# Shared expert's units between the router's operations, first-choice rows added on POOL, zero fills behind the load of x

**Trace summary.** How to read it: one execution, slowest core, us unless ns; L and a number is a source line. 1 busy time by engine, 2 the same in 40 slices (tenths; PEclk the granted TensorE clock), 3 DMA queues, 4 the chain that set the end, 5 groups by cost and what they waited for, 6 DMA issues and landing times.

```text
span 2151.1 us, 33789 instructions
## 1 busy us (share of the span) xinstructions
PE 1786.2 (83%) x10700; PEld 1520.8 (71%) x10700; DVE 1200.9 (56%) x2633; ACT 961.3 (45%) x2799; POOL 1101.9 (51%) x820
## 2 busy tenths in 40 slices
PE   2995899977948999996399994975999999549996
PEld 2895788967846777775288883754777777448886
DVE  5546787766465777776233326035677777523333
ACT  1342445532426777775033324052776776313332
POOL 7625554458045555644678722113555544486932
PEclk9998999988979999998599996986999999769998
DMA  7241000013320000010344422000000001134522
GB/s 226 94 140 54 1 26 11 21 46 105 116 57 13 25 13 12 17 39 28 102 160 152 155 62 59 0 1 8 25 13 12 24 5 40 59 124 133 184 69 74
DMA packets 111636, 134.98 MB, mean 63 GB/s; under 512 B 20112, under 2 KB 97424, under 8 KB 111248
## 3 DMA queue, kind: packets, MB, share of 16 engines
q1 hardware_dynamic: 86128, 98.35, 14.5%
q10 hardware_dynamic: 19232, 18.09, 2.5%
q0 software_dynamic: 6144, 16.79, 2.5%
HBM read 105.67 MB, written 27.53 MB: 62 GB/s over the span
## 4 chain that ended last, share of the span: by engine, by line
PE 56%; DVE 19%; ACT 13%; issue 6%; POOL 3%; DMA 1%; ACTq 1%; DVEq 0%; SPq 0%; POOLq 0%
PE psum L76 17%; PE psum L78 15%; PE psum L77 15%; ACT d2a_pr L1283 3%; ACT d1a_pr L1283 3%; PE psum L1523 2%; DVE d1a_pT_lo L1371 2%; DVE d2a_pT_lo L1371 2%; POOL scattered L436 2%; DVE x L462 1%; DVE stats L174 1%; PE psum L1159 1%; DVE d2a_kT_lo L1327 1%; DVE d1a_kT_lo L1327 1%; ACT d2a_kT_hi L1255 1%
## 5 line engine op out<-in xcount | busy, mean ns | idle before, releaser
L1039 POOL TENSOR_TENSOR d2a_pr<-d2a_pr,d2a_col 128x512 f32<-128x512 f32 x64 | 93.9, 1468 | 156.0 <-DVE d2a_col L1396 156.0
L1039 POOL TENSOR_TENSOR d1a_pr<-d1a_pr,d1a_col 128x512 f32<-128x512 f32 x64 | 93.9, 1467 | 154.4 <-DVE d1a_col L1396 154.4
L233 PE MATMUL psum<-ident,xn 128*128 128x128 f32 x128 | 31.4, 426 | 124.4 <-DVE xn L192 67.5
L1283 ACT ACTIVATE d1a_pr<-psum,d1a_col 128x128 f32<-128x128 f32 (+1 forms) x256 | 104.1, 419 | 36.4 <-DVE d1a_col L1377 35.6
L1283 ACT ACTIVATE d2a_pr<-psum,d2a_col 128x128 f32<-128x128 f32 (+1 forms) x256 | 104.1, 419 | 36.4 <-DVE d2a_col L1377 35.6
L233 PEld LDWEIGHTS psum<-ident,xn 128*128 128x128 f32 x128 | 23.6, 214 | 130.8 <-ACT xn L214 57.6
L1628 DVE TENSOR_TENSOR d1m_hf<-psum,d1m_relu 128x512 f32<-128x512 f32 x46 | 31.8, 692 | 149.0 <-ACT d1m_relu L1574 149.0
L1628 DVE TENSOR_TENSOR d2m_hf<-psum,d2m_relu 128x512 f32<-128x512 f32 x46 | 31.8, 692 | 148.7 <-ACT d2m_relu L1574 148.7
L1488 POOL TENSOR_TENSOR d2m_wts_lo<-raw,d2m_wts_hi 128x2048 fp32r<-128x2048 f32 x24 | 110.4, 4599 | 1.9
L1488 POOL TENSOR_TENSOR d1m_wts_lo<-raw,d1m_wts_hi 128x2048 fp32r<-128x2048 f32 x24 | 110.4, 4598 | 1.9
L1039 POOL TENSOR_TENSOR a_pr<-a_pr,a_col 128x512 f32<-128x512 f32 (+1 forms) x32 | 46.9, 1467 | 114.2 <-DVE a_col L1396 114.2
(11 more groups left out here) (545 smaller groups left out, 7231.1 us busy)
## 6 DMA issues: line engine op xcount, KB each, us to landing
raw<-in_L_ffn_w SPq DMA_DIRECT2D x48, 1024.0 KB
s_xg<-scattered SPq DMA_DIRECT2D x46, 128.0 KB, 2.3
mixed<-s_y SPq DMA_DIRECT2D x46, 128.0 KB, 1.7
raw<-in_L_ffn_wq SPq DMA_DIRECT2D x16, 256.0 KB, 2.9
raw<-in_L_ffn_wo SPq DMA_DIRECT2D x16, 256.0 KB, 2.7
d1m_xg<-scattered ACTq DMA_DIRECT2D x23, 128.0 KB, 2.1
mixed<-d1m_y ACTq DMA_DIRECT2D x23, 128.0 KB, 1.7
d2m_xg<-scattered ACTq DMA_DIRECT2D x23, 128.0 KB, 2.1
```

The costliest lines, as they stand in the source:

```text
L233: i = c.nc.tensor.transpose(c.psum[:, t // 2, at:at + P], self.rows[:, t, k * P:(k + 1) * P], c.ident[:, :])
L1039: gp.tensor_tensor(p, p, self.col[:, u % self.SLOTS, 3, :].unsqueeze(2).broadcast_to([P, HG, k]), ALU.mult).then_inc(self.p_ready, 1)
L1283: i = a.activation(self.pr[:, slot, h, 0:k], scores[:, h, :], ACT.Exp, scale=self.scale if self.rope else 1.0, bias=self.col[:, slot, 1, h ...
```

**Old kernel.**

- median of 3 runs: 2150.99 us (2147.43 to 2152.15)
- profiled execution: 2153.64 us, span 2151.1 us
- TensorE (PE): 1786.2 us busy, 83%
- VectorE (DVE): 1200.9 us, 56%
- GpSimd (POOL): 1101.9 us, 51%
- ScalarE (ACT): 961.3 us, 45%
- mean granted TensorE clock: 0.921
- chain that ended last: PE 56%, DVE 19%, ACT 13%, issue 6%, POOL 3%, DMA 1%

**Computes.**

```
x = x + 0.5 * ffn0(layernorm(x))            # s1: 8 experts + shared expert, SwiGLU
x = x + attn0(layernorm(x))                 # a0: windowed attention, 16 heads, rope
x = x + 0.5 * ffn0(layernorm(x))            # s2
x = x + 0.5 * decoder(layernorm(x))         # d1: attention, then 8 ReLU experts (d1m)
x = x + gated_recurrence(layernorm(x))      # rg
x = x + 0.5 * decoder(layernorm(x))         # d2: the same weights as d1 (d2m)
```

```
def ffn0(x):                                # tokens [1024, 256]
    probs = softmax(x @ Wr)                 # 8 experts
    weights, selected = top_k(probs, 2)     # not normalized
    moe = sum over the 2 chosen e of weights * swiglu(x, Wg[e], Wu[e], Wd[e])   # F = 176
    shared = sigmoid(x @ Wsg) * swiglu(x, Sg, Su, Sd)                           # F = 704
    return moe + shared

def swiglu(x, wg, wu, wd):
    return silu(x @ wg) * (x @ wu) @ wd

def moe(h):                                 # in the decoder; top 2 of 8, normalized weights
    return sum over the 2 chosen e of w_e * ((relu(h @ w1[e]) * (h @ w3[e])) @ w2[e])   # F = 1024
```

**Patch.**

1. Router, SwiGLU stages: VectorE calls `meanwhile` at seven places of its chain instead of one; each call does `hidden` of the next unit and `low` of the one before. TensorE counts after the fourth unit's `up` (`COUNT_AT = 3`) instead of the first, and no longer waits for the slots there. The router's PSUM banks move from 4 and 5 to 6 and 7.
2. End of a SwiGLU stage: VectorE adds the first-choice rows ahead of the last late unit, the second-choice rows behind it, and takes the shared expert's last sum out of PSUM after both.
3. End of a ReLU stage: POOL multiplies the first-choice rows by their shares and adds them to x after its gathers, two operations over 8 tiles each; VectorE adds the second-choice rows. POOL, and the load of the recurrence's weights on SP, wait for all stores to `mixed`.
4. Start: the zero fills of `scattered` and `mixed` wait until x has landed.

```diff
--- before.py
+++ after.py
@@ -249,7 +249,7 @@
 
 
 
-    LOGITS_BANK, COUNT_BANK = 4, 5
+    LOGITS_BANK, COUNT_BANK = 6, 7
     PITCH = 16
 
     def __init__(self, core, name, cols, norm, split, weight_split, shared):
@@ -314,7 +314,8 @@
             s.activation(self.gate[:, 0, :], self.sums[:, :, E], ACT.Exp, scale=-1.0)
         s.activation(self.ex[:, :, :], self.lg[:, :, :], ACT.Exp).then_inc(self.exp_ready.sem, 1)
 
-    def vector(self, dve, owner, meanwhile=None):
+    def vector(self, dve, owner, meanwhile=lambda: None):
+
         c, v = self.core, self.core.nc.vector
         steps = c.steps_taken
 
@@ -341,21 +342,24 @@
         if self.shared:
             v.tensor_scalar(self.gate[:, 0, :], self.gate[:, 2, :], 0.5, None, ALU.mult).then_inc(self.gate_ready.sem, 1)
         settled(v.tensor_tensor(self.probs[:, :, :], self.ex[:, :, :], inv.unsqueeze(2).broadcast_to(wide), ALU.mult))
+        if self.shared:
+            dve.wait_ge(*self.gate_ready(1))
+        meanwhile()
         other = self.probs[:, :, :].unsqueeze(2).broadcast_to([P, NT, E, E])
         own = self.probs[:, :, :].unsqueeze(3).broadcast_to([P, NT, E, E])
         v.tensor_tensor(self.above[:, :, :, :], other, own, ALU.is_gt)
         settled(v.tensor_tensor(self.tied[:, :, :, :], other, own, ALU.is_equal))
+        meanwhile()
         settled(v.tensor_tensor(self.tied[:, :, :, :], self.tied[:, :, :, :],
                                 c.earlier[:, :, :].unsqueeze(1).broadcast_to([P, NT, E, E]), ALU.mult))
         settled(v.tensor_tensor(self.above[:, :, :, :], self.above[:, :, :, :], self.tied[:, :, :, :], ALU.add))
+        meanwhile()
         settled(v.reduce_sum(self.lg[:, :, :], self.above[:, :, :, :], AX.X))
         v.tensor_scalar(self.chosen[:, :, :], self.lg[:, :, :], TOPK - 0.5, None,
                         ALU.is_lt).then_inc(self.chosen_ready.sem, 1)
         for j in range(TOPK):
             v.tensor_scalar(self.is_nth[:, j, :, :], self.lg[:, :, :], float(j), None, ALU.is_equal)
-        if meanwhile:
-            dve.wait_ge(*self.gate_ready(1))
-            meanwhile()
+        meanwhile()
 
         rank, counts = self.counts()
         held, begins, ends = (self.tiles[:, j, :] for j in range(3))
@@ -415,10 +422,9 @@
         self.y_stored = [t(f"y{k}", 16 * ((STEPS + 1 - k) // 2)) for k in range(2)]
         self.marked, self.marks = t("marked", self.MARKS), 0
         self.fetched = [t(f"fetched{j}", 16 * NT) for j in range(TOPK)]
-        self.added = t("added", TOPK * NT)
+        self.added = t("added", self.FIRST_ADDS + NT)
         self.xT_ready, self.xT_hi, self.xT_split = t("xT", STEPS), t("xT_hi", STEPS), t("xT_split", STEPS)
         self.y_ready = t("y", STEPS)
-        self.ready = self.added(TOPK * NT)
 
     def after(self, pool, tally, value, high):
 
@@ -449,18 +455,14 @@
                     self.back[j][:, t, :], None, self.mixed,
                     bass.IndirectOffsetOnAxis(ap=self.router.slots[:, j, t:t + 1], axis=0)).then_inc(self.fetched[j].sem, 16)
 
-    def add_results(self, dve):
+    def add_results(self, dve, j):
         c, v = self.core, self.core.nc.vector
-        dve.wait_ge(*self.router.share_ready(1))
-        for k in range(2):
-            dve.wait_ge(*self.y_stored[k](16 * ((STEPS + 1 - k) // 2)))
-        for j in range(TOPK):
-            dve.wait_ge(*self.fetched[j](16 * NT))
-            for t in range(NT):
-                if j:
-                    dve.wait_ge(*self.added(t + 1))
-                v.scalar_tensor_tensor(c.x[:, t, :], self.back[j][:, t, :], self.router.share[:, j, t:t + 1],
-                                       c.x[:, t, :], ALU.mult, ALU.add).then_inc(self.added.sem, 1)
+        dve.wait_ge(*self.fetched[j](16 * NT))
+        for t in range(NT):
+            if j:
+                dve.wait_ge(*self.added(min(t + 1, self.FIRST_ADDS)))
+            v.scalar_tensor_tensor(c.x[:, t, :], self.back[j][:, t, :], self.router.share[:, j, t:t + 1],
+                                   c.x[:, t, :], ALU.mult, ALU.add).then_inc(self.added.sem, 1)
 
 
 class SwigluMixture(Dispatch):
@@ -475,8 +477,10 @@
     UP_BANK, HT_BANK, ACC_BANK = 0, 2, 4
     XT_BANK, HT2_BANK, Y_BANK = 2, 4, 6
     EARLY, LATE_TILES = 5, 2
+    COUNT_AT = 3
     DEPTH = 4
     MARKS = 2
+    FIRST_ADDS = NT
 
     def __init__(self, core, name, w, norm, prev, scattered, mixed):
         self.core, self.w, self.norm, self.prev, self.follow = core, w, norm, prev, None
@@ -499,6 +503,7 @@
         self.up_ready, self.silu_ready, self.h_ready = t("up", 2 * n), t("silu", 2 * n), t("h", 2 * n)
         self.hT_ready, self.hi_ready, self.hT_split = t("hT", n), t("hi", n), t("hT_split", n)
         self.down_done, self.taken = t("down", n), t("taken", NT // 2)
+        self.ready = self.taken(NT // 2)
         self.xg_ready = [t(f"xg{j}", 16 * len(range(j, STEPS, self.DEPTH))) for j in range(self.DEPTH)]
         self.up2_ready, self.silu2_ready, self.h2_ready = ts("up", STEPS), ts("relu", STEPS), ts("h", STEPS)
         self.hT2_ready, self.hi2_ready, self.hT2_split = ts("hT", STEPS), ts("hT_hi", STEPS), ts("hT_split", STEPS)
@@ -576,6 +581,8 @@
             g.tensor_tensor(wa.lo, a, f32(wa.hi), ALU.subtract)
             g.tensor_tensor(wd.lo, d, f32(wd.hi), ALU.subtract).then_inc(self.split_done.sem, 1)
         self.gather(pool)
+        for k in range(2):
+            pool.wait_ge(*self.y_stored[k](16 * ((STEPS + 1 - k) // 2)))
 
     def plan(self, v, settled, expert, last):
         settled(v.tensor_scalar(expert[:, :], expert[:, :], float(E - 1), None, ALU.min))
@@ -619,9 +626,8 @@
             for j in range(len(units) + 2):
                 if j < len(units):
                     up(units[j])
-                if counting and j == 0:
+                if counting and j == self.COUNT_AT:
                     self.router.count(pe)
-                    pe.wait_ge(*self.router.slots_ready(1))
                 if 1 <= j <= len(units):
                     turn(units[j - 1])
                 if j >= 2:
@@ -774,8 +780,8 @@
             r.then_inc(self.hT_split.sem, 1)
 
         def shared(units, done=0):
-            for j in range(len(units) + 1):
-                if done <= j < len(units):
+            for j in range(done, len(units) + 1):
+                if j < len(units):
                     hidden(units[j])
                 if j >= 1:
                     low(units[j - 1])
@@ -804,8 +810,17 @@
             v.tensor_tensor(to, src, f32(self.turned_hidden(self.hT.hi, s)[0]), ALU.subtract).then_inc(self.hT2_split.sem, 1)
 
         early = (NT - self.LATE_TILES) // 2
-        self.router.vector(dve, self, lambda: hidden(self.units[0][0]))
-        shared(self.units[0], 1)
+        begun = [0]
+
+        def meanwhile():
+            j = begun[0]
+            hidden(self.units[0][j])
+            if j:
+                low(self.units[0][j - 1])
+            begun[0] += 1
+
+        self.router.vector(dve, self, meanwhile)
+        shared(self.units[0], begun[0])
         take(range(early), len(self.units[0]))
         for s in range(-2, STEPS):
             if s + 2 < STEPS:
@@ -814,10 +829,16 @@
                 hidden2(s + 1)
             if 0 <= s < STEPS:
                 low2(s)
-        shared(self.units[1])
+        late = self.units[1]
+        shared(late[:3])
+        dve.wait_ge(*self.router.share_ready(1))
+        self.add_results(dve, 0)
+        shared(late[3:])
+        for k in range(2):
+            dve.wait_ge(*self.y_stored[k](16 * ((STEPS + 1 - k) // 2)))
+        self.add_results(dve, 1)
+        dve.wait_ge(*self.added(TOPK * NT))
         take(range(early, NT // 2), self.PAIRS * NT)
-        dve.wait_ge(*self.taken(NT // 2))
-        self.add_results(dve)
 
 
 class Attention:
@@ -1423,6 +1444,7 @@
     HF = F1 // 2
     NH = HF // P
     MARKS = 2 * (E - 2) + 2
+    FIRST_ADDS = 1
 
     def __init__(self, core, name, w, norm, prev, h, scattered, mixed):
         self.core, self.w, self.norm, self.prev, self.hres, self.follow = core, w, norm, prev, h, None
@@ -1444,8 +1466,10 @@
         self.up_ready, self.relu_ready, self.h_ready = (t(n, 2 * STEPS) for n in ("up", "relu", "h"))
         self.hT_ready, self.hT_hi, self.hT_split = (t(n, 2 * STEPS) for n in ("hT", "hT_hi", "hT_split"))
         self.down_done, self.half_added = t("down", STEPS), t("half_added", 1)
+        self.first_scaled = t("first_scaled", 1)
         self.back_free = self.half_added(1)
         self.raw_free = [self.split_done(3 * E)]
+        self.ready = self.added(1 + NT)
 
     def sync(self, sp):
         c, w = self.core, self.w
@@ -1487,6 +1511,15 @@
                 pool.wait_ge(*self.split_hi(n + 1))
                 g.tensor_tensor(w.lo, raw, f32(w.hi), ALU.subtract).then_inc(self.split_done.sem, 1)
         self.gather(pool)
+        back = self.back[0][:, :, :]
+        pool.wait_ge(*self.router.share_ready(1))
+        pool.wait_ge(*self.fetched[0](16 * NT))
```

(9 more changed lines are left out.)

**Forecast.** The prediction took the kernel to be bound by its chain, not by a full engine. Its terms, -17 - 5.5 - 3.2 - 3.5 + 1.5 = -27.7 us, gave 2123 us, between 2110 and 2137 us.

**Effect.** The edit saved 0.74% of the run time.

The changed kernel takes 2135.45 us in the median of four runs (2129.88 to 2139.54), the kernel before 2151.57 us. The ratio is 0.9926, with a 95% interval of 0.9899 to 0.9953: about 16 us less. The forecast was 2123 us, 28 us less; the time lies inside the range, near its upper end.

A forecast was written before the change was run, and what follows sets the result against it.

The forecast's parts named there:

- Units in the router: Both SwiGLU stages: seven units multiplied on VectorE between router operations start expert steps near 91 us, not 99.7: -17 us.
- Additions at the ends of the SwiGLU stages: SwiGLU stages' ends: row additions overlap the last units but delay the last unit's product; 2.7 us a stage, -5.5 us.
- First-choice rows on POOL, last ReLU stage (d2): End of the last ReLU stage: eight of sixteen additions move to POOL, free after its gathers; -3.2 us.
- First ReLU stage (d1): First ReLU stage's end: last store becomes short, but the load and ScalarE's weight split start later; only -3.5 us.
- Zero fills behind x: Kernel start: fills started after x let x land sooner, but the norm's root later; charged +1.5 us.

**Why the prediction was right in direction and too large in size.**

**The main cause.** Nearly all of the gain is the shared expert's units that VectorE and TensorE now work on while the router's small operations run. With these units taken out again, TensorE counting after the first unit and waiting for the slots as before, and all the rest of the change left in, the kernel took 2149.94 us instead of 2135.45 us: 14.5 us of the 16 us. Before, TensorE waited 9.5 us for the choice of experts and 5.6 us for the slots in the first SwiGLU stage (s1); afterwards, in the same stretch, it waited 3.2 us in all.

**Units in the router: forecast -17 us, measured -14.5 us.** I had said that about 13 us of units would be done early in each stage, and that the expert steps would begin near 91 us because the scatter came 8 us later. The six tiles ahead of the expert steps were done 15.3 us earlier in s1 and 11.8 us earlier in the second such stage (s2). The steps of s1 did begin near 91 us (TensorE's wait for their first rows ended at 90.8 us), but not for my reason, so that hit was luck: the scatter began at 61.2 us instead of 59.7 us, only 1.5 us later. It did not even wait for the slots there: they were ready at 57.4 us (55.8 us before), and POOL, which splits weights first, was free only at 61.0 us (59.5 us before). In s2 the scatter did wait for the slots, and these came 4.9 us later in the stage than before, the scatter 2.1 us later. What I did not see is the chain behind the scatter. POOL issues the scatter (20 us), then splits one more weight piece. SP's queue holds the load of the last weight piece, which waits for that split, ahead of the loads of the first rows. The rows were issued at 87.14 us in s1, and TensorE, done with its six tiles at 82.5 us, waited 8.4 us; in s2 it waited 4.7 us. With the rows' loads put ahead of that weight piece the kernel took 2125.64 us, 9.8 us less, and TensorE's wait for rows in s1 fell to 2.7 us, so this floor is shown.

**A part of it is the clock.** Behind that wait TensorE's granted clock was 0.50 for the stretch from 90.5 to 95.5 us, the 1.2 GHz level, where it had been 1.00 before the change. The first stored result came 6.7 us earlier, though the rows' first operation on VectorE came 7.7 us earlier (91.91 against 99.58 us), which puts the clock's part in s1 at about 1 us, an estimate from these two traces. With the rows' loads moved ahead, the same stretch had a clock of 1.00. The Trainium skill, "TensorE: Matmul & The Clock Gate", section "What's actually happening", describes such a step between a cold level of 1.2 GHz and a warm level of 2.4 GHz; by that description, the trace agrees.

**Additions at the ends of the SwiGLU stages: forecast -5.5 us, measured about nothing.** I had said that the additions, fourteen of which took 5.64 us behind the last product, would overlap the last units and gain 2.7 us a stage net of the delay. With all additions put back behind the last unit the kernel took 2134.65 us, 0.8 us less. Only the eight first-choice additions (3.24 us) stand ahead of the last unit; the eight second-choice ones (3.26 us) still stand behind it. And the delay is larger than the additions: VectorE now also finishes the third unit before it multiplies the last one, where it did this the other way round. Between its last operations on the third and on the last unit lay 6.0 us with the change and 1.4 us with the additions put back; from there to the next norm it was 5.1 us in s1 and 5.8 us in s2, against 9.2 and 10.0 us. Together that is 11.1 and 11.8 us with the change, 10.6 and 11.4 us with the additions put back, and 10.6 us in both stages before: the change cost 0.5 and 1.2 us here. This term of the sum was wrong.

The stage's end now also waits for the second-choice rows, 0.4 us in s1 and 1.2 us in s2. One of their gathers, issued by POOL while VectorE did the first-choice additions, took 3.12 us instead of 0.96 us in s1 and 3.51 us in s2. With the additions behind the unit a gather that was issued while VectorE did the same eight additions took only 1.22 us, so what stretched the others is not shown.

The Trainium skill, "SBUF — State Buffer", section "SBUF: two separate sides", says that VectorE and GpSimd share a pair of ports as an exclusive lock, which an operation of GpSimd, or one of VectorE with two inputs in SBUF against a GpSimd operation that reads SBUF, holds for the whole instruction. One addition on VectorE that took 7.21 us instead of 0.40 us beside POOL's weight split of 6.92 us, in the first ReLU stage with POOL's additions taken out, agrees with it. For the gathers such a lock is no full account: an addition takes 0.40 us, and the gathers were held by some 2.2 and 2.6 us.

**First-choice rows on POOL, last ReLU stage (d2): forecast -3.2 us, measured +0.5 us.** I had called POOL free after its gathers. It is, but only from 2121.2 us on, and its two operations over 128x2048 elements take 3.61 and 4.50 us, one behind the other. The two operations ended at 2129.4 us, 3.6 us behind the landing of the last store (issued at 2124.01 us; a store took 1.7 us). From that store's issue to the end of the last addition it was 8.2 us before and 8.7 us after. The saved time became a wait for POOL. With POOL's two operations taken out it was 8.2 us again.

**First ReLU stage (d1): forecast -3.5 us, measured -3.3 us.** From the last store's issue to the next norm's root it was 20.75 us before and 17.47 us after. I had said that the last store becomes short, but that the weight load, and with it ScalarE's weight split ahead of the root, comes later. So it was: VectorE had the variance ready at 1287.6 us, and the root waited until 1301.7 us for ScalarE's weight split and the table load behind it. With POOL's two operations taken out and the new waits for the stores kept, it was 19.95 us. There the store was shorter too (1.72 us instead of 6.87 us), but the sixteen additions then stood beside the whole of POOL's weight split, and from the first of them to the norm it was 14.5 us instead of 10.2 us, so only 0.8 us was left. The other 2.5 us come from POOL's additions. Over the whole kernel, POOL's two operations, taken out in both ReLU stages, made 1.1 us of difference, which is within the spread of the runs.

**Zero fills behind x: forecast +1.5 us, not settled.** I had said that x lands sooner but the root comes later. VectorE did begin on x at 8.98 us instead of 13.24 us, and the norm's root came 2.9 us later. But the normalization took 2.93 us instead of 7.25 us, as POOL, whose weight pieces then arrived late, stood idle for most of it, and the router's chain began 2.8 us earlier. With the fills at once again the kernel took 2133.04 us (2131.31 to 2140.37), 2.4 us less, while s1 ended 2.0 us later in its trace, which is of the slowest run. The runs don't part these.

**The sum.** The units' -17 us stands against -14.5 us; the other terms, -10.7 us together, against -1.3 us, whose interval includes zero. The gain of 3.3 us in d1 can't be told apart in the totals, as stages that the change doesn't touch vary by as much: the attention of d1 took 384.97 us in the trace before and 388.09 us in the one after, but 385.86 us in that with POOL's operations taken out.

**What to carry to other kernels.**

When idle time of the busiest engine is filled, ask at once what it will wait for next: here rows that a slower engine scatters, and a load that stands in a queue behind another one that waits. Read the order of that queue; putting the load that is needed first ahead of the other was worth 9.8 us. Work moved to another engine pays only if that engine ends before the event that set the end before, and eight operations put ahead of a unit on an engine that the unit needs are paid in full, and more where they part two units that had overlapped.

**What the runs showed of the hardware that I had not expected.**

- An indirect gather's issue on POOL took 0.95 to 0.96 us by itself. One issued amid eight additions of two operands in SBUF took 3.12 and 3.51 us with the change, and 2.97 to 3.97 us in four variants that keep these additions ahead of the last unit, but 1.22 us where they stood behind it.
- Fourteen such additions took 5.63 us alone and 12.37 us beside one POOL operation of 6.92 us. The whole difference lay in one addition, which took 7.21 us; POOL's operation took 6.92 us also where VectorE stood idle.
- Eight normalizing operations of 128x256 took 2.93 us where POOL was idle for most of them, and 7.25 us beside its weight split.
- After 8.4 us without work TensorE's granted clock was 0.50, the 1.2 GHz level, from 90.5 to 95.5 us; in the kernel without that wait it was 1.00 there.
